# Retention and a 16-expert mixture on eight cores: the output projection moved ahead of expert blocks, five expert streams

## The edit

- The expert blocks run in five streams of up to 16 blocks; the fifth one begins with its first block in the second round, and its gate and up weights go where Wout was, once the projection is done.
- The first weights, those of stream 0, are gathered before the conversion of the down weights is complete (its down weights straight from the float32 tensor), Wout is loaded there as well, and the rows of blocks 0 to 3 as soon as the token table is ready. The gathers no longer wait for one another.
- The group norm is finished in block 0 and applied in place to the retention output in bf16. The projection runs in four parts of four token tiles, behind the gate and up matmuls of blocks 0 to 3. VectorE and ScalarE write s back in bf16, over the retention output. The bias row and the scaling of Wout are gone.
- In the tail TensorE forms the sums only, in four pairs of banks. Each x tile has a buffer of its own; eight are requested during the last blocks and eight right behind the last expert output. The output has four buffers instead of three. Half of the diagonals are made late.

```diff
-NS = 4
-PER = 20
+NS = 5
+PER = 16
 NX = 6
 NY = 5
 EPS = 1e-5
 GAMMA = [1.0 - 2.0 ** (-5 - math.floor(8 * (2 * hp) / NH)) for hp in range(NP)]
 G128 = [float(np.float32(g ** 128)) for g in GAMMA]
 
+ORDER = [(s, r) for r in range(PER) for s in range(NS) if s < 4 or r >= 1]
+ORDER = [(s, r - 1 if s == 4 else r) for s, r in ORDER]
+STEP = {sr: i for i, sr in enumerate(ORDER)}
...
+            def load_xf(lo, hi):
+                for t in range(lo, hi):
+                    sync.dma_start(out=xf[t], in_=x_d[t * 128:(t + 1) * 128, :]).then_inc(d_xf[t], 16)
+
             for i in range(NB):
-                r, s = i // NS, i % NS
+                s, r = ORDER[i]
                 b = PER * s + r
+                if i == 76:
+                    sync.wait_ge(t_y, STEP[0, PER - 1] + 1)
+                    load_xf(0, 4)
                 if i == 77:
-                    sync.wait_ge(t_y, 76)
-                    for t in range(2):
-                        sync.dma_start(out=xf[t], in_=x_d[t * 128:(t + 1) * 128, :]).then_inc(d_xf[t], 16)
+                    sync.wait_ge(t_y, STEP[1, PER - 1] + 1)
+                    load_xf(4, 8)
                 sync.wait_ge(a_ye, i + 1)
                 sync.wait_ge(v_ye, i + 1)
                 sync.dma_start(out=y_d[b * 128:(b + 1) * 128, :], in_=yb[i % NY]).then_inc(d_ys[i % NY], 16)
-            for t in range(2, 6):
-                sync.dma_start(out=xf[t], in_=x_d[t * 128:(t + 1) * 128, :]).then_inc(d_xf[t], 16)
+            load_xf(8, NT)
             for t in range(NT):
                 sync.wait_ge(v_f, t + 1)
-                sync.dma_start(out=out_d[t * 128:(t + 1) * 128, :], in_=of[t % 3]).then_inc(d_out[t % 3], 16)
-                if t + 6 < NT:
-                    sync.dma_start(out=xf[t % 6], in_=x_d[(t + 6) * 128:(t + 7) * 128, :]).then_inc(d_xf[t % 6], 16)
-            sync.wait_ge(d_out[0], 16 * 6)
-            sync.wait_ge(d_out[1], 16 * 5)
-            sync.wait_ge(d_out[2], 16 * 5)
+                sync.dma_start(out=out_d[t * 128:(t + 1) * 128, :], in_=of[t % 4]).then_inc(d_out[t % 4], 16)
+            for q in range(4):
+                sync.wait_ge(d_out[q], 64)
...
-            for n in range(32):
-                if n >= 2:
-                    gpsimd.wait_ge(d_cv[n % 2], 16 * (n // 2))
-                e, h = n // 2, n % 2
-                gpsimd.dma_start(out=wdb_d[e * 128:(e + 1) * 128, h * 2048:(h + 1) * 2048],
-                                 in_=wd_d[e * 128:(e + 1) * 128, h * 2048:(h + 1) * 2048]).then_inc(d_cv[n % 2], 16)
+            def convert(lo, hi):
+                for n in range(lo, hi):
+                    if n >= 2:
+                        gpsimd.wait_ge(d_cv[n % 2], 16 * (n // 2))
+                    e, h = n // 2, n % 2
+                    gpsimd.dma_start(out=wdb_d[e * 128:(e + 1) * 128, h * 2048:(h + 1) * 2048],
+                                     in_=wd_d[e * 128:(e + 1) * 128, h * 2048:(h + 1) * 2048]
+                                     ).then_inc(d_cv[n % 2], 16)

+            convert(0, 20)
+            gpsimd.wait_ge(t_V, 2 * NT)
+            gpsimd.wait_ge(d_xn, 16 * NT)
+            gpsimd.dma_start(out=wout, in_=wout_d).then_inc(d_wo, 16)
+            gpsimd.wait_ge(v_idx, 1)
+            gather(wgu[0], wgu_d, 0, d_wgu[0])
+            gather(wd[0], wd_d, 0, d_wd[0])
+            convert(20, 24)
+            gpsimd.wait_ge(v_tok, 1)
+            for i in range(4):
+                rows(i)
+            convert(24, 32)
+            gpsimd.wait_ge(t_k, 24)
+            gather(wgu[1], wgu_d, PER, d_wgu[1])
             gpsimd.wait_ge(d_cv[0], 256)
             gpsimd.wait_ge(d_cv[1], 256)
-            gpsimd.wait_ge(v_idx, 1)
-            gpsimd.wait_ge(t_V, 2 * NT)
-            gpsimd.wait_ge(d_xn, 16 * NT)
-            gather(wgu[0], wgu_d, 0, d_wgu[0])
-            gpsimd.wait_ge(d_wgu[0], 16)
-            gather(wd[0], wdb_d, 0, d_wd[0])
-            gpsimd.wait_ge(d_wd[0], 16)
-            gather(wgu[1], wgu_d, PER, d_wgu[1])
-            gpsimd.wait_ge(d_wgu[1], 16)
             gather(wd[1], wdb_d, PER, d_wd[1])
-            gpsimd.wait_ge(d_wd[1], 16)
-            gpsimd.wait_ge(t_k, 24)
+            gpsimd.wait_ge(t_k, NI)
+            for i in range(4, NX):
+                rows(i)
+            gpsimd.wait_ge(t_o, NI)
             gather(wgu[2], wgu_d, 2 * PER, d_wgu[2])
-            gpsimd.wait_ge(d_wgu[2], 16)
-            gpsimd.wait_ge(v_tok, 1)
-            gpsimd.wait_ge(t_k, NI)
-            for i in range(NX):
-                rows(i)
             gather(wd[2], wdb_d, 2 * PER, d_wd[2])
-            gpsimd.wait_ge(t_o, NI)
             gpsimd.wait_ge(a_sb, NI)
             gather(wgu[3], wgu_d, 3 * PER, d_wgu[3])
             gather(wd[3], wdb_d, 3 * PER, d_wd[3])
-            gpsimd.dma_start(out=wout, in_=wout_d).then_inc(d_wo, 16)
+
+            def down_weights(i):
+                s, r = ORDER[i]
+                if r >= 1:
+                    gpsimd.wait_ge(t_y, STEP[s, r - 1] + 1)
+                gather(wd[s], wdb_d, PER * s + r, d_wd[s])
+
             for i in range(4, NB):
-                r, s = i // NS, i % NS
-                b = PER * s + r
+                s, r = ORDER[i]
                 if i + 2 < NB:
                     gpsimd.wait_ge(t_xt, i + 3 - NX)
                     rows(i + 2)
-                gpsimd.wait_ge(t_u, i - 3)
-                gather(wgu[s], wgu_d, b, d_wgu[s])
-                gpsimd.wait_ge(t_y, i - 3)
-                gather(wd[s], wdb_d, b, d_wd[s])
+                if r >= 1:
+                    gpsimd.wait_ge(t_u, STEP[s, r - 1] + 1)
+                else:
+                    gpsimd.wait_ge(t_s, NT)
+                gather(wgu[s], wgu_d, PER * s + r, d_wgu[s])
+                if i >= 5:
+                    down_weights(i - 1)
+            down_weights(NB - 1)
...
+                if i < 4:
+                    tensor.wait_ge(a_s, 4 * (i + 1))
+                    tensor.wait_ge(v_s, 4 * (i + 1))
...
-            def bias_row():
-                tensor.wait_ge(d_wo, 16)
-                tensor.wait_ge(v_gb, 1)
-                for h in range(2):
-                    for k in range(NK):
-                        mm = tensor.matmul(PS[0:1, (6 + h) * 512:(7 + h) * 512], biasb[:, k:k + 1],
+            def s_project(t):
+                if t == 0:
+                    tensor.wait_ge(d_wo, 16)
+                if t % 4 == 0:
+                    tensor.wait_ge(v_on, 8 * (t // 4 + 1))
+                if t >= 2:
+                    tensor.wait_ge(a_s, t - 1)
+                    tensor.wait_ge(v_s, t - 1)
+                if t % 4 == 1 and t > 4:
+                    tensor.wait_ge(a_ye, t // 4)
+                    tensor.wait_ge(v_ye, t // 4)
+                p = 6 if t % 2 == 0 else 3
+                for k in range(NK):
+                    for h in range(2):
+                        mm = tensor.matmul(bank(p + h), oT[k][:, t * 128:(t + 1) * 128],
                                            wout[:, k * 1024 + h * 512:k * 1024 + (h + 1) * 512],
                                            start=(k == 0), stop=(k == NK - 1))
-                mm.then_inc(t_br, 1)
+                mm.then_inc(t_s, 1)
 
             tensor.wait_ge(a_kt, NI)
             tensor.wait_ge(v_m, 2 * NI)
             for i in range(NB + 1):
                 if i < NB:
                     gate(i)
+                    if i == 0:
+                        gn_sums()
                     up(i)
                 if i + 1 < NB:
                     x_turn(i + 1)
-                if i == 1:
-                    gn_sums()
                 if i >= 1:
                     down(i - 1)
                 if i < NB:
                     h_turn(i)
-                if i == 20:
-                    bias_row()
-
-            def s_project(t):
-                if t >= 2:
-                    tensor.wait_ge(v_t1, t - 1)
-                for h in range(2):
-                    for k in range(NK):
-                        tensor.matmul(bank((t % 2) * 2 + h), oT[k][:, t * 128:(t + 1) * 128],
-                                      wout[:, k * 1024 + h * 512:k * 1024 + (h + 1) * 512],
-                                      start=(k == 0), stop=False)
-                    mm = tensor.matmul(bank((t % 2) * 2 + h), orow, brow[:, h * 512:(h + 1) * 512],
-                                       start=False, stop=True)
-                mm.then_inc(t_s, 1)
+                if i < 4:
+                    for t in range(4 * i, 4 * i + 4):
+                        s_project(t)
 
             def z_sum(t):
                 tensor.wait_ge(d_yg[t % 4], 64 * (t // 4 + 1))
-                if t >= 2:
-                    tensor.wait_ge(a_z, t - 1)
+                tensor.wait_ge(v_dg, 4 * (t + 1))
+                if t >= 4:
+                    tensor.wait_ge(a_z, t - 3)
                 for h in range(2):
                     for j in range(4):
-                        mm = tensor.matmul(bank(4 + (t % 2) * 2 + h), dg[t * 4 + j],
```

(139 more changed lines are left out.)

## What the kernel has to compute

```python
# x: (8, 2048, 1024) float32; 16 heads of 64; 16 experts with inner size 512, top 4 of 16
xn = layernorm(x)
# retention
Q, K, V = xn @ Wq, xn @ Wk, xn @ Wv                 # per head
scores = Q @ K.T * decay_mask / sqrt(64)
c = scores @ V                                      # (B, L, 1024)
c = group_norm(c over (64 channels of a head, L)) * gn_weight + gn_bias
s = c @ Wout
# experts
combine = route(xn)                                 # (tokens, 16), four weights not zero
f = sum_e combine[:, e] * ((silu(xn @ w_gate[e].T) * (xn @ w_up[e].T)) @ w_down[e].T)
out = x + s * silu(f)
```

## Baseline

| | before |
|---|---|
| median of three timings | 1066.28 us (1047.49 to 1107.01) |
| time of the profiled execution | 1050.21 us |
| its span (core 1) | 1048.6 us |
| cores | 1005.8 to 1048.6 us |
| TensorE matmul busy | 879.5 us, 84% |
| GpSimd busy | 322.8 us, 31% |
| matmuls of s_project (L611) | 256, 63.8 us |
| matmuls of the gate (L538) | 632, 161.4 us |
| DMA | 177.33 MB, mean 169 GB/s |

### Its profile

How to read it: one execution, slowest core, us unless ns; L and a number is a source line. 1 busy time by engine, 2 the same in 40 slices (tenths; PEclk the granted TensorE clock), 3 DMA queues, 4 the chain that set the end, 5 groups by cost and what they waited for, 6 DMA issues and landing times.

```text
span 1048.6 us, 16641 instructions; the slowest of 8 cores (1005.8 to 1048.6 us)
## 1 busy us (share of the span) xinstructions
PE 879.5 (84%) x5362; PEld 424.4 (40%) x5362; DVE 372.4 (36%) x811; ACT 339.5 (32%) x583; POOL 322.8 (31%) x348
## 2 busy tenths in 40 slices
PE   1789999999994076997899978899988999967996
PEld 0333344545552033443344444444443444522442
DVE  3333027788852023322123332333332222202433
ACT  1333226555564022432233332333332333301111
POOL 0000000000001232443344443434443444146760
PEclk9898878889997588999899998999998999987999
DMA  9998799999975696359973496938387746388995
GB/s 212 279 268 213 126 104 106 101 100 108 102 115 124 144 212 143 81 101 198 274 191 82 110 216 164 279 94 204 81 163 220 171 111 139 114 240 250 300 323 199
DMA packets 64226, 177.33 MB, mean 169 GB/s; under 512 B 24400, under 2 KB 25680, under 8 KB 58384
## 3 DMA queue, kind: packets, MB, share of 16 engines
q0 software_dynamic: 40384, 116.22, 58.5%
q1 hardware_dynamic: 23760, 60.06, 16.9%
HBM read 528.76 MB, written 50.07 MB: 552 GB/s over the span
## 4 chain that ended last, share of the span: by engine, by line
PE 44%; DMA 39%; issue 6%; another core or an unknown queue 4%; ACT 3%; POOL 2%; DVE 1%; ACTq 0%; SPq 0%; POOLq 0%; DVEq 0%
DMA wdb<-wd 16%; DMA arena<-wgu,arena 16%; PE parena L538 11%; PE parena L547 9%; PE parena L568 7%; PE parena L528 3%; PE parena L611 3%; PE parena L374 3%; DMA arena<-xT 2%; PE parena L382 2%; PE parena L624 2%; ACT arena L1125 2%; DMA arena<-x 1%; DMA arena<-wv 1%
## 5 line engine op out<-in xcount | busy, mean ns | idle before, releaser
L538 PE MATMUL parena<-arena 128*128 128x512 bf16 x632 | 161.4, 401 | 66.0 <-ACT arena L1125 33.4
L289 POOL DMA_INDIRECT arena<-wdb,arena x79 | 78.1, 989 | 305.2 <-PE parena L568 264.4
L994 DVE TENSOR_TENSOR arena<-arena,parena 128x512 bf16<-128x512 f32 x79 | 54.3, 688 | 318.7 <-PE parena L547 281.0
L547 PE MATMUL parena<-arena 128*128 128x512 bf16 x632 | 153.3, 386 | 0.0
L568 PE MATMUL parena<-arena 128*128 128x512 bf16 x632 | 149.3, 379 | 1.3 <-DVE arena L1006 1.3
L1125 ACT COPY arena<-parena 128x1024 bf16<-128x1024 bf16 x79 | 79.9, 1012 | 212.9 <-PE parena L528 124.5
L538 PEld LDWEIGHTS parena<-arena 128*128 128x128 bf16 x632 | 59.2, 101 | 136.8 <-issue 85.0
L1136 ACT ACTIVATE arena<-parena 128x512 f32<-128x512 f32 x79 | 47.2, 597 | 166.6 <-PE parena L538 152.6
L547 PEld LDWEIGHTS parena<-arena 128*128 128x128 bf16 x632 | 63.4, 100 | 79.6 <-issue 9.0
L289 POOL DMA_INDIRECT arena<-wgu,arena x79 | 78.4, 992 | 42.8 <-issue 31.9
L1000 DVE CAST arena<-parena 128x512 bf16<-128x512 f32 x79 | 54.7, 692 | 103.8 <-PE parena L568 103.8
(11 more groups left out here) (127 smaller groups left out, 877.6 us busy)
## 6 DMA issues: line engine op xcount, KB each, us to landing
y<-arena SPq DMA_DIRECT2D x79, 256.0 KB
arena<-x SPq DMA_DIRECT2D x32, 512.0 KB, 19.7
wdb<-wd POOLq DMA_DIRECT2D x32, 512.0 KB, 10.4
arena<-xT SPq DMA_DIRECT2D x8, 1024.0 KB, 18.2
out<-arena SPq DMA_DIRECT2D x16, 512.0 KB
arena<-wqk POOLq DMA_DIRECT2D x8, 512.0 KB, 11.0
xnr<-arena SPq DMA_DIRECT2D x16, 256.0 KB, 13.0
arena<-wv POOLq DMA_DIRECT2D x2, 1024.0 KB, 14.8
```

The lines of the kernel that those rows point to most:

```text
L289: gpsimd.indirect_dma_start(out=dst, out_offset=None, in_=src, in_offset=bass.IndirectOffsetOnAxis(ap=IDX[:, col:col + 1], axis=0), bounds ...
L538: mm = tensor.matmul(bank(0), xb[i % 2][:, k * 128:(k + 1) * 128], wg[s][:, k * 512:(k + 1) * 512], start=(k == 0), stop=(k == NK - 1))
L547: mm = tensor.matmul(bank(1), xb[i % 2][:, k * 128:(k + 1) * 128], wu[s][:, k * 512:(k + 1) * 512], start=(k == 0), stop=(k == NK - 1))
```

## On the chip

New time over old: 0.962, so faster.

| | before | after |
|---|---|---|
| median of ten timings | 1052.42 us (1040.78 to 1107.01) | 1018.59 us (1002.8 to 1048.52) |
| time of the profiled execution | 1050.21 us | 1010.39 us |
| its span | 1048.6 us (core 1) | 1008.8 us (core 3) |
| cores | 1005.8 to 1048.6 us | 960.4 to 1008.8 us |

The ratio is 0.962 (95% interval 0.9539 to 0.9701): 3.8% faster, 40 us of the 1050 us that the prediction started from. Either kernel has executions in which cores of one die show a lower granted clock and the time is longer: the ratio leaves them out, both profiles are of such executions, and on cores 4 to 7, the die with the higher clock in both (0.928 to 0.947), the first three differences of the next table are +3.3, -43.9 and -10.4 us.

The account below looks back on a forecast made before the run. Bounds: weight transfers at the experts' start, their lead in the expert stretch, data movement in the tail. Gains of about 0, 30 plus 3, and 16 us sum to about 50 off 1050: 1000 us, range 970 to 1032.

Parts of the forecast that it names:

- Expert stretch: In the expert blocks: the fifth stream's longer lead takes 30 us off waits and slow matmuls, the bias row saves 3.
- Start: Ahead of the experts' fourth block: four blocks and sixteen projections fill the hole, ending at about 418 us; gain about 0.
- Tail: After the experts: transfers saturated at 320 GB/s, so the 64 us of projection leave only in part; 108 us, gain 16.
- The rival that did not come: In the experts: TensorE without pauses held at 0.81 of its clock, time about 1100 us; chance of slower 0.05.
- The sum: Whole kernel: about 50 us off 1050, so 1000 us.

## Review

### Why the prediction was nearly right, and where its steps missed

**The main cause.** The change is 3.8% faster (ratio 0.962) because expert weights are requested earlier against their use. Between the fourth block and the last the median core needs 462.7 us instead of 509.5; TensorE's waits in that stretch are 18.2 us instead of 52.0, 16.9 instead of 41.7 of them for gate weights. Its matmuls are busy for 443.2 us instead of 457.2: the 16 matmuls of the bias row (3.6 us) are gone, and fewer of the others stand behind a wait, where eight take 3.57 us instead of 1.73. Two parts of the change do this: the fifth stream, and the order in which GpSimd issues its gathers. With either one taken out of the changed kernel three quarters of the gain in the stretch remain: it is 474.9 us without the fifth stream (1018.2 us in all, ratio 0.9757) and 474.9 us with the old order (1012.46 us, ratio 0.9706). The order alone, put into the kernel before, gives 474.2 us (1019.7 us, ratio 0.9785). As that run lacks the early gathers and still has the bias row, and yet stands within 1 us of the changed kernel without its fifth stream, the rest of the change adds nothing that can be seen in this stretch. The two parts are not additive. Both buy lead for the same transfers, and a wait that is gone can't be removed twice; that this is the reason is argued. Five streams alone in the kernel before were not tried.

**Expert stretch: right mechanism, wrong owner, too small.** The prediction took 33 us off for the longer lead and the bias row, and gave 30 of them to the fifth stream. Measured were 46.8 us, and with the order in place the fifth stream is worth 12 of them. Its size rested on the 31.5 us that TensorE waits for gate weights on core 1; the median core waits 52.4 us for them. The step that failed was the reading of the old lead. It was counted in blocks, from the stream's previous block. GpSimd issues in program order, and its gather of gate and up weights stood behind a wait for a down matmul and two other gathers of about 1 us each; it went out at 608.98 us though its up matmuls were through at about 603.6. These 5.4 us are most of what TensorE then waited (chain and TensorE's timeline of the kernel before, core 1):

```profile
608.98 22.60 DMA arena<-wgu,arena
```

```profile
631.82 3.57 PE L538 MATMUL parena<-arena 128*128 128x512 bf16 x8 [7.16 <-DMA arena<-wgu,arena]
```

The profile before has it in sum, too:

```profile
L289 POOL DMA_INDIRECT arena<-wdb,arena x79 | 78.1, 989 | 305.2 <-PE parena L568 264.4
L289 POOL DMA_INDIRECT arena<-wgu,arena x79 | 78.4, 992 | 42.8 <-issue 31.9
```

GpSimd stood idle for 264.4 us ahead of its down-weight gathers (wdb) for the down matmul (L568), and for 42.8 us ahead of the gate and up weights (wgu), 31.9 of them its own issue and none for an up matmul. The wait that held these back had been passed under another name. The Trainium skill (Perfetto Trace Analysis, DMA Instruction — SWDGE (GPSIMD)) says that the profiler's end of such an instruction is the end of its descriptors' generation and not of the data movement. The trace agrees: 0.99 us on GpSimd for the gather issued at 608.98 us, and 22.60 us in the chain until its data had landed.

**Start: the sum right, the conclusion wrong.** The prediction had four blocks and sixteen projections fill the hole in front, so that the fourth block ends where it did: measured +2.4 us at its down matmul. From that it concluded that the projection costs nothing there. It compared with the hole of the kernel before, and not with the one that the early gathers leave. With the projection put back into the tail (and four streams) the kernel took 996.53 us, against 1018.2 us with it in front, ratios 0.9555 (0.948 to 0.9629) and 0.9757 (0.967 to 0.9844). The fourth block comes 24 us earlier, and the tail is 2 us longer. The hole that is left without the projection is 32.7 us of waiting for weights; the projection keeps TensorE busy for 57.6 us. So this part of the change, the one that gives it its name, is a loss of about 20 us with four streams. Whether five streams gain as much from putting it back was not tried; Wout and the fifth stream share a place.

**Tail: direction right, size and cause wrong.** The prediction took 16 us off and called the tail bound by its bytes, since transfers ran at about 320 GB/s with a share of 1.00. Measured were 9.5 us in the median; on core 1, from whose 124 us the prediction started, 13.5. With 8.3 MB of x left out, in a run where only 16 columns of each x tile were loaded, the tail took 109.2 us against 109.3 (104.8 against 107.0 on cores 4 to 7), and over 100 us of it on one core the mean rate was 239 GB/s, with a DMA share below 0.8 in three quarters of them. At 320 GB/s these bytes would have been 26 us. A share of 1.00 did not say that the end hung on it. What stays is the issue of 64 gathers by GpSimd (core 3 of the changed kernel: count, busy us, mean ns, idle before):

```profile
L370 POOL DMA_INDIRECT arena<-y,arena x64 | 67.6, 1056 | 58.5 <-DMA y<-arena 32.0 <-issue 16.2 <-remote 10.3
```

Busy 67.6 us and 0.25 us between two (16.2) are 84 of the 93 us from first to last. Cut at the first and the last gather, the tails of the traces (medians, us) say where the 9.5 us are:

| | last down matmul to first gather | first to last gather | last gather to the end |
|---|---|---|---|
| the kernel before | 5.1 | 89.8 | 24.8 |
| the changed kernel | 7.4 | 87.0 | 15.4 |
| without the bytes of x | 4.2 | 88.7 | 16.7 |
| four streams | 11.4 | 87.7 | 16.3 |
| four streams, projection in the tail | 10.3 | 87.3 | 18.2 |

The 64 gathers take 87 to 90 us whatever else stands in the tail. The change shortened what follows the last of them, by 9.4 us. In the run with four streams and the projection in the tail that part is 18.2 us against 16.3 without it, so the projection is worth about 2; the other 7 or so came with the rest of what changed there, which no run separates: buffers, PSUM banks, and 32 matmuls that added the bias row, busy for 12.3 us (core 1). The time ahead of the first gather grew, as x is loaded there: it is 4.2 us without the bytes of x, and 11.4 with four streams, which is where 4.0 of that run's 5.1 us more in the tail stand. No run took gathers away either, so that their issue is the limit is read from the traces, not tested.

**The rival that did not come.** The prediction feared that a TensorE without pauses is held at 0.81 of its clock. From 350 to 425 us core 3 was busy for 75 of 75 us, the other cores for at least 23.9 of each 25 us, and the granted clock was 1.00 on all eight, its upper level of 2.4 GHz. In the mean of each core's expert stretch it was 0.96 to 0.99. The Trainium skill (TensorE: Matmul & The Clock Gate, The HAM clock gate) has a limiter that takes a die to 13/16 of its clock once three of its cores run dense matmuls. The 0.81 of the early stages (175 to 200 us in the profile before) fits that figure; the projection bursts, in which all eight cores do dense matmuls at the same time, do not, and here the measurement decides.

**The sum.** 50 us predicted; 51 us measured on the median core (2.4 - 46.8 - 9.5 is 54 by the stages' own medians), but 40 us by the ratio, which goes by the slowest core. The time, 1018.59 us, lies within the stated range of 970 to 1032 us. That the total came close is in part luck: it hides two errors of opposite sign, 14 us too little from the experts and 6.5 us too much from the tail.

### What to carry to other kernels

Where one engine issues all gathers in program order, look at what each issue waits for and what stands behind it: a wait for a late event ahead of the largest transfer takes as much lead from it as a missing buffer. Before work is moved into a hole, ask how long the hole will be once the rest of the change is in; here early gathers had left 32.7 us of it for 57.6 us of work, and the tail that the work left had room for it. A DMA share of 1.00 in a stretch is a reason to test, not a bound: take the bytes away and see whether the end moves.

### What was not expected of the hardware

- 8.3 MB less in and just ahead of the tail changed it by 0.1 us in the median (109.3 to 109.2 us) and by 2.2 us on cores 4 to 7, though the share of the DMA engines in the tail of the kernel before was 1.00 for 50 us.
- GpSimd needed 87 to 90 us from the first to the last of its 64 gathers in the tail (medians of five kernels), with 64 us of projection beside them or none, with the bytes of x or without.
- TensorE was granted its full clock through three stretches of 25 us with 25.00 us of matmuls each (350 to 425 us, core 3 of the changed kernel), and 0.81 from 175 to 200 us, just as busy (25.00 us, in the profile before). What tells the two apart stays open.
